# The first router group and half of the first shared step moved into attention's end, with row tiles 4 to 7 prepared there

## The edit

In the last full body of attention, PE also does the router's product for group 0 (half of it after turning the last values, half after turning the last attention rows) and turns row tiles 4 and 5; ScalarE normalizes tiles 4 to 7 there and VectorE splits tiles 4 and 5. After the last output projection, PE computes the first half of `up(0)`. The results stay in four PSUM banks (`lead.products`) placed over `b_rt` and later `c_fc`. The feed-forward block begins with the copy of the router's result, then turns tiles 6 and 7. Some SBUF places are exchanged so that the new early writes lie over free memory.

```diff
...
 
+            def lead_turn_later(t):
+                pe.wait_ge(lead.xn_done, t + 1)
+                pe.wait_ge(e_done, B * HP + 1)
+                for m in range(KT):
+                    last = nc.tensor.transpose(lead.products[:, 2 + t % 2, m * P:(m + 1) * P], lead.xn[1][:, t % 4, m * P:(m + 1) * P], ident[:, :])
+                last.then_inc(lead.tx_done, 1)
+
+            def lead_router(parts):
+                if 0 in parts:
+                    pe.wait_ge(mx_done, B * HP + 1)
+                    pe.wait_ge(lead.gwl_done, 1)
+                    pe.wait_ge(lead.xl_done, 4)
+                for m in parts:
+                    matmul3(nc, lead.products[:, 1, :], (lead.gwh[:, m, :], lead.gwl[:, m, :]), (lead.xh[0][:, m, :], lead.xl[0][:, m, :]),
+                            m == 0, m == KT - 1)
+
+            def lead_up():
+                pe.wait_ge(lead.w_done, 1)
+                for m in range(KT):
+                    o = slice(m * P, (m + 1) * P)
+                    matmul3(nc, lead.products[:, 0, :], (lead.w[0][:, 0, o], lead.w[0][:, 1, o]), (lead.xh[0][:, m, :], lead.xl[0][:, m, :]),
+                            m == 0, m == KT - 1)
+
             def body(b, live):
...
                     if isinstance(b, int) and b == B and i == 10:
-                        pe.wait_ge(lead.xl_done, 4)
+                        lead_router((0, 1))
                     for d, q in quads(i, live, LAGV):
...
                                 use(b + d, what, n, parts)
+                    if isinstance(b, int) and b == B and i == 11:
+                        lead_router((2, 3))
+                    if isinstance(b, int) and b == B and i == 12:
+                        lead_turn_later(4)
+                        lead_turn_later(5)
 
             bodies(pe, body)
+            lead_up()
 
...
                             lead_low(i - 6)
+                        if i == 14:
+                            lead_low(4)
+                            lead_low(5)
                     for step, what, n in ENDS:
...
                 over(dve)
-                dve.wait_ge(frstd_done, 2)
-                nc.vector.scalar_tensor_tensor(out=lead.shift_by[:, 0:4], in0=fmean[:, 0:4], scalar=-1.0, in1=frstd[:, 0:4],
+                dve.wait_ge(frstd_done, 4)
+                nc.vector.scalar_tensor_tensor(out=lead.shift_by[:, 0:8], in0=fmean[:, 0:8], scalar=-1.0, in1=frstd[:, 0:8],
                                                op0=ALU.mult, op1=ALU.mult).then_inc(lead.shift_done, 1)
...
                 dve.wait_ge(lead.xh_done, t + 1)
-                at = slice(t * P, (t + 1) * P)
-                nc.vector.tensor_tensor(lead.xl[0][:, :, at], gm[:, t % 2, :].rearrange("p (m s) -> p m s", s=P),
-                                        as_f32(lead.xh[0][:, :, at]), ALU.subtract).then_inc(lead.xl_done, 1)
+                at = slice(t % 4 * P, (t % 4 + 1) * P)
+                turned = (gm[:, t % 2, :] if t < 4 else lead.products[:, 2 + t % 2, :]).rearrange("p (m s) -> p m s", s=P)
+                nc.vector.tensor_tensor(lead.xl[t // 4][:, :, at], turned, as_f32(lead.xh[t // 4][:, :, at]), ALU.subtract)\
+                    .then_inc(lead.xl_done, 1)
 
...
                     act.wait_ge(lead.shift_done, 1)
-                nc.scalar.activation(lead.xn[0][:, t, :], X[:, t, :], ACT.Identity, scale=frstd[:, t:t + 1],
+                nc.scalar.activation(lead.xn[t // 4][:, t % 4, :], X[:, t, :], ACT.Identity, scale=frstd[:, t:t + 1],
                                      bias=lead.shift_by[:, t:t + 1]).then_inc(lead.xn_done, 1)
...
                 act.wait_ge(lead.tx_done, t + 1)
-                nc.scalar.copy(lead.xh[0][:, :, t * P:(t + 1) * P], gm[:, t % 2, :].rearrange("p (m s) -> p m s", s=P))\
-                    .then_inc(lead.xh_done, 1)
+                at = slice(t % 4 * P, (t % 4 + 1) * P)
+                turned = (gm[:, t % 2, :] if t < 4 else lead.products[:, 2 + t % 2, :]).rearrange("p (m s) -> p m s", s=P)
+                nc.scalar.copy(lead.xh[t // 4][:, :, at], turned).then_inc(lead.xh_done, 1)
 
...
                         values_out(b + d, q)
+                    if isinstance(b, int) and b == B and i == 9:
+                        for t in range(4, 8):
+                            lead_normal(t)
+                    if isinstance(b, int) and b == B and i == 13:
+                        lead_high(4)
+                        lead_high(5)
 
...
             groups = {}
-            for name in ("xh1", "xh0", "xl0", "xh2", "xh3", "xl1", "xl2", "xl3"):
+            for name in ("xh3", "xh0", "xl0", "xh2", "xh1", "xl1", "xl2", "xl3"):
                 groups[name] = sb(view, name, [P, KT, C], FP32R)
             sb(view, "gap", [P, KT * P * 2])
-            for g in range(NT // 4):
+            for g in (0, 3, 2, 1):
                 groups["xn%d" % g] = sb(view, "xn%d" % g, [P, 4, C])
             self.xh, self.xl, self.xn = ([groups["%s%d" % (k, g)] for g in range(NT // 4)] for k in ("xh", "xl", "xn"))
+        with nc.psum_tensor("c_lead", [P, 4, C], FP32) as products:
+            self.products = products
         self.raw_in = [nc.alloc_semaphore("c_raw_in%d" % k) for k in range(3)]
...
             pool.wait_ge(scattered, 16 * 2 * NT)
-            pool.wait_ge(rl_done, G)
+            pool.wait_ge(rl_done, G - 1)
             fetch(0)
...
 
-            shifts(4, NT - TB)
+            shifts(8, NT - TB)
             for t in range(TB):
...
             nc.vector.tensor_scalar(var[:, NT - TB:NT], mv[:, :, 1], EPS, None, ALU.add).then_inc(var_done, 1)
-            low_x(4, 8)
+            low_x(6, 8)
             for n in range(3):
...
             def logits_out(g):
-                act.wait_ge(rl_done, g + 1)
+                if g:
+                    act.wait_ge(rl_done, g)
                 if g:
                     act.wait_ge(rt_done, g)
-                nc.scalar.copy(lg[:, :], rl[:, :]).then_inc(lg_done, 1)
+                nc.scalar.copy(lg[:, :], rl[:, :] if g else lead.products[:, 1, :]).then_inc(lg_done, 1)
 
...
                     act.wait_ge(hl_done, n - 1)
-                nc.scalar.activation(s[:, n % 2, :], fc[:, n % 2, 0, :], ACT.Silu).then_inc(s_done, 1)
+                nc.scalar.activation(s[:, n % 2, :], fc[:, n % 2, 0, :] if n else lead.products[:, 0, :], ACT.Silu).then_inc(s_done, 1)
 
...
 
-            act.wait_ge(shift_done, 2)
-            normalize(4, 6)
             logits_out(0)
-            high_x(4, 6)
-            normalize(6, 8)
             high_x(6, 8)
+            act.wait_ge(shift_done, 2)
             for n in range(3):
...
             def router(g):
-                if g == 0:
-                    pe.wait_ge(gwl_done, 1)
-                else:
-                    pe.wait_ge(lg_done, g)
+                pe.wait_ge(lg_done, g)
                 pe.wait_ge(xl_done, 4 * g + 4)
...
 
-            router(0)
-            transpose_x(4, 6)
             for n in range(3):
-                up(n, (0,))
+                if n:
+                    up(n, (0,))
+                else:
+                    pe.wait_ge(lg_done, 1)
                 transpose_x(6 + 4 * n, 8 + 4 * n)
```

More of the change, by code:

```diff
@@ L2266, in product_out @@
                 nc.scalar.copy(ye[:, n % 2, :], ey[:, n % 2, :]).then_inc(ye_done, 1)
+            logits_out(0)
+            high_x(6, 8)
             act.wait_ge(shift_done, 2)
-            normalize(4, 6)
-            logits_out(0)
-            high_x(4, 6)
-            normalize(6, 8)
-            high_x(6, 8)
             for n in range(3):
```

## What the kernel has to compute

```python
x = x + attn(layernorm(x))                    # retention
x = x + xattn(layernorm(x), ctx, pos, pos)    # cross attention, 32 heads of 16
xf = layernorm(x)                             # 2048 rows of 512: what the change prepares
router = xf @ gate_w.T                        # 8 experts; kept as f32 split in two parts
probs = softmax(router); top_p, top_i = top_k(probs, 2)
h = silu(xf @ expert_fc1[e].T) * (xf @ expert_fc2[e].T)      # E = 8, 352 wide
y = sum_e combine[:, e] * (h @ expert_proj[e].T)
s1, s2 = xf @ shared_fc1.T, xf @ shared_fc2.T                 # 1408 wide
shared = (silu(s1) * s2) @ shared_proj.T
x = x + y + sigmoid(xf @ shared_gate_w.T) * shared
```

## The kernel as it stood

| | |
|---|---|
| median of 3 runs | 1384.25 us (1378.92 to 1385.75) |
| profiled execution: its own time, its span | 1384.43 us, 1382.6 us |
| granted TensorE clock, mean | 0.99 |
| PE busy | 1325.1 us (96%), 8442 matmuls |
| DVE, ACT, POOL busy | 821.8, 486.8, 517.0 us |
| chain that ended last, PE's share | 44% |

### Its profile

One profiled execution on the slowest core, in us unless ns is written; L12 is line 12 of the kernel. 1 busy time (PEld: TensorE's weight loads), 2 busy tenths in 40 slices (PEclk: granted clock), 3 DMA queues, 4 the chain that ended last, 5 costly groups with the idle time before them and its releaser, 6 DMA issues. The chain is left out here.

```text
span 1382.6 us, 24123 instructions
## 1 busy us (share of the span) xinstructions
PE 1325.1 (96%) x8442; PEld 1067.7 (77%) x8442; DVE 821.8 (59%) x1495; ACT 486.8 (35%) x764; POOL 517.0 (37%) x370
## 2 busy tenths in 40 slices
PE   7999999998799999999889999999999999999998
PEld 5777788876666777677458788888888898899987
DVE  6766667788788888888643556555531222222238
ACT  4222333334366565665556111111101232232321
POOL 1122222235543344344042008541133686565065
PEclk9999999999899999999899999999999999999999
DMA  7993000002755555456300003240010544443257
GB/s 258 321 322 111 0 0 0 0 9 85 203 169 154 166 161 146 138 167 176 101 3 22 23 24 143 86 149 23 23 39 0 191 141 142 142 162 121 77 183 243
DMA packets 85035, 159.83 MB, mean 116 GB/s; under 512 B 8576, under 2 KB 61952, under 8 KB 81536
## 3 DMA queue, kind: packets, MB, share of 16 engines
q1 hardware_dynamic: 78688, 124.19, 28.6%
q0 software_dynamic: 6272, 34.61, 6.9%
HBM read 109.22 MB, written 69.47 MB: 129 GB/s over the span
## 5 line engine op out<-in xcount | busy, mean ns | idle before, releaser
L1526 ACT ACTIVATE b_pf<-b_rt,b_zero 128x1024 f32<-128x1024 f32 x128 | 142.9, 1116 | 120.8 <-PE b_rt L1197 120.4
L1366 DVE TENSOR_REDUCE b_mx<-b_rt 128x4 f32<-128x1024 f32 x128 | 156.3, 1221 | 36.1 <-PE b_rt L1185 35.6
L2071 DVE SCALAR_TENSOR_TENSOR residual<-c_yp,c_shared,residual 128x512 f32<-128x512 f32 x128 | 92.3, 745 | 104.8 <-PE c_yp L43 100.7
L41 PE MATMUL c_fc<-c_xh,c_w 128*128 128x512 f32 x352 | 137.7, 391 | 0.0
L43 PE MATMUL c_fc<-c_xh,c_w 128*128 128x512 f32 x352 | 137.1, 389 | 0.0
L42 PE MATMUL c_fc<-c_xl,c_w 128*128 128x512 f32 x352 | 137.0, 389 | 0.0
L2236 ACT ACTIVATE c_s<-c_fc 128x512 f32<-128x512 f32 x44 | 26.3, 598 | 227.9 <-PE c_fc L43 216.8
L41 PE MATMUL c_fc<-c_ring,c_xTl 128*128 x312 | 105.3, 338 | 1.1 <-DVE c_xTl L2076 0.7
L2085 DVE TENSOR_TENSOR c_hTl<-c_eh,c_hTh 128x384 fp32r<-128x384 f32 x39 | 21.8, 558 | 136.8 <-ACT c_hTh L2260 136.8
L43 PE MATMUL c_fc<-c_ring,c_xTh 128*128 x312 | 100.5, 322 | 0.0
L42 PE MATMUL c_fc<-c_ring,c_xTh 128*128 x312 | 100.5, 322 | 0.0
(11 more groups left out here) (418 smaller groups left out, 3482.3 us busy)
## 6 DMA issues: line engine op xcount, KB each, us to landing
weights_b<-b_pack SPq DMA_DIRECT2D x128, 200.0 KB
c_eraw<-in_c_we POOLq DMA_DIRECT2D x8, 2176.0 KB, 9.9
b_pack<-b_hi SPq DMA_DIRECT2D x56, 256.0 KB, 2.5
c_rows_in<-in_b_ctx SPq DMA_DIRECT2D x39, 256.0 KB, 9.7
c_rows_out<-in_b_ctx SPq DMA_DIRECT2D x39, 256.0 KB, 10.0
c_xe<-c_rows_in SPq DMA_DIRECT2D x39, 256.0 KB
c_rows_out<-c_ye SPq DMA_DIRECT2D x39, 256.0 KB
c_wraw<-in_c_ws SPq DMA_DIRECT2D x11, 768.0 KB, 4.2
```

What stands on the lines that cost most here:

```text
L41: nc.tensor.matmul(out, ll, rh, start=start, stop=False)
L1366: nc.vector.tensor_reduce(out=mx[:, :, 2 * p:2 * p + 2].rearrange("p t e -> p e t"), in_=rt[:, 0:2, :].rearrange("p e (t s) -> p e t s", s ...
L1526: nc.scalar.activation(pf[:, s:s + 2, :], rt[:, 2:4, :], ACT.Exp, scale=XD ** -0.5, bias=zero[:, :]).then_inc(e_done, 1)
L2071: nc.vector.scalar_tensor_tensor(out=X[:, t, :], in0=yp[:, (n * 4 + k) % 3, :], scalar=shared[:, t:t + 1], in1=X[:, t, :], op0=ALU.mult, o ...
```

## Forecast, written ahead of the run

PE was taken to bound both sides of the boundary: 5.7 us saved behind less 2.1 ahead is 3.6, or 2.0 where the low clock stays; taken as 3, so 1381.3 us, range 1376.5 to 1385.5.

## On the chip

The edit hardly moved the run time (-0.21%).

| | before | after |
|---|---|---|
| median | 1383.08 us (20 runs) | 1380.22 us (20 runs, 1376.85 to 1384.51) |
| ratio, 95% interval | 1 | 0.9979 (0.9971 to 0.9988) |
| profiled execution: time, span | 1384.43 us, 1382.6 us | 1377.38 us, 1375.6 us |
| PE busy in it | 1325.1 us | 1321.9 us |

The change saves 2.9 us, by the interval 1.7 to 4.0. The two profiled spans differ by 7.0 us, which is more than the change makes: the executions were already 1.47 us apart before they reached it. So the traces are compared over two stretches with a common start, a group of logits matmuls that PE reaches after a wait of 0.30 us (702.39 us before, 700.92 after). Stretch A ends at the first turned router logits, stretch B at the start of the fourth copy of them into `c_L`. Of the 7.0 us, 3.0 lie in stretch B and 2.5 behind it.

The account below looks back on a forecast made before the run.

Parts of the forecast that it names:

- What bounds: Both sides of the attention/feed-forward boundary: PE bounds them, so only work moved into gaps or run at a better clock is gained.
- Behind the boundary: Start of the feed-forward: router group, turning of two tiles and half an up step leave; 4.4 of 10.1 us stay, 5.7 off.
- Ahead of it: Attention's end: added router matmuls (2.8 us) and transposes (1.0); projection starts at 718.1 instead of 716.2, feed-forward 2.1 us later.
- The low clock: Attention's last projection: first eight matmuls stood 0.43 us apart after PE's idle stretch; with gaps filled they may keep 0.23.
- All later work is PE's and simply shifts: After the feed-forward's start: all later work is PE's and only shifts, so the 3.6 us sum (2.0 at low clock) stays.
- the forecast's terms without it: Both sides of the boundary: the saving forecast for the case where the low clock stays, 2.0 us in place of 3.6.

## Afterwards

### Why the prediction was right in the sum, and where some of its steps missed

The forecast was 1381.3 us, 3 less than the 1384.25 known then for the kernel before; the median came out at 1380.22 us, 2.9 less (1.7 to 4.0) than the 1383.08 of 20 runs. The range, 1376.5 to 1385.5 us, held the kernel before too, so that the time falls into it says little about the mechanism. Two stretches of the traces say more. Both begin at the same group of PE's matmuls in attention's end; the first ends where the feed-forward's first router logits are turned, the longer one at the fourth copy of such logits. Point by point:

**What bounds.** PE was taken to bound both sides of the boundary between attention and the feed-forward, so that only work moved into its idle time counts. The runs bear this out. The main cause of the gain is PE work that moved into PE's own gaps ahead of attention's last projection: router group 0 and the turning of two tiles, 12 matmuls and 8 transposes. With these moved and the half step left where it was, the first stretch took 28.61 us in place of the 30.8 of the kernel before at full clock, 2.2 less, and the kernel took 1379.61 us, a ratio of 0.9976 (0.9961 to 0.9992), as fast as the whole change at 0.9979. With the half step alone moved the stretch took 32.04 us and the kernel 1384.10 us, 1.0004 (0.9987 to 1.0021). The 2.2 us are shown by the traces; that all of the gain in time comes from there is not, as said below.

**Behind the boundary** 5.7 us were to fall away, with 4.4 of 10.1 left. After, ScalarE's first instruction of the feed-forward started at 724.85 us and the turned logits at 729.17: 4.3 us. Right.

**Ahead of it** the projection was to start 1.9 us later, because ScalarE's cast of the attention rows would come late, and the feed-forward 2.1 later. Counted from the common group of matmuls, the projection started 15.22 us after it in place of 13.85, 1.4 later: the four normalizations took 2.93 us and ScalarE's cast began at 714.10, in time for PE, which went into the projection without a wait. ScalarE's first instruction of the feed-forward came 23.93 us after that group in place of 22.39, 1.5 later. So from that group to the first turned logits the change saved 4.15 us between the two profiled executions, where the sum had 3.6.

**The low clock** was taken as a property of the kernel before: its projection had begun at half clock (7.28 us for 24 matmuls, mean granted clock 0.77) and was to keep full clock once the gaps were filled. It did, at 5.72 us and 1.00. But two further profiled executions of the kernel before, with the same waits, had full clock there too, and so had the one with the half step alone moved. In those two of the kernel before the stretch took 30.86 and 30.82 us, so what the change saves without any low clock is 30.8 less 28.25, or 2.6 us, up to the first turned logits. PE's waits there fell from 0.78 + 1.06 + 1.20 to 0.91, which is 2.1 of it; the overlap of back-to-back matmuls (0.39 us long, 0.23 apart), lost once at each gap, is 0.3 more by my estimate. The other 1.6 us come only where the low clock would have struck. The Trainium skill ("TensorE: Matmul & The Clock Gate", Part 1) says of the half-rate matmuls at a kernel's start that their number varies from run to run. The three executions, one low and two full, show that in the middle of this kernel, too, the same code can meet either clock.

**"All later work is PE's and simply shifts"** is the step that failed. By the fourth copy of the router's logits the saving was 3.0 us in place of 4.15. The shorter start of the feed-forward moved VectorE's subtraction `c_hl` (two inputs in SBUF) from after GpSimd's subtraction for weight slice 2 into it: it took 3.99 us in place of 0.69 and ended only when GpSimd's had, the split of the next tiles stood behind it, and PE waited 0.76 us for that. With GpSimd's split made to start later and nothing else changed, `c_hl` took 0.69 us, the wait was gone, the stretch was 1.1 us shorter and the kernel took 1379.34 us, 0.9969 of before (0.9951 to 0.9987); the times of the two can't be told apart. The Trainium skill ("SBUF — State Buffer", SBUF: two separate sides) says that VectorE with two SBUF inputs and a GpSimd instruction that reads SBUF take one port pair in turn, each for its whole instruction; the 3.99 us beside GpSimd's 3.51 agree, and so does that `c_s`, which has one input in PSUM, kept its 0.69 us beside GpSimd's subtraction (730.20 us, in the run without the half step).

So the sum held by luck: two misses offset each other, 0.6 us too little saved ahead and 1.1 given back later that it didn't have, and a clock gain of 1.6 us was entered that two of three executions don't have. What the change gives without any low clock is 1.5 us (58.3 less 56.84, to the fourth copy), where the forecast's terms without it make 2.0; against an execution that had it the gain is 3.0. The measured 2.9 lies at the upper end of that. The mean granted clock was 0.9887 over 20 executions after and 0.9872 over 34 before, these from the experiments' chip; over 1380 us that is 4.1 us less at half clock, worth at most half of it, 2.1 us. Over these and the experiments' executions, a mean clock lower by 0.001 went with 0.7 us more in the same kernel (a line fitted to 101 executions), which makes it 1.0 us by estimate. Fixed part and clock part together, 2.5 us, come within the interval of the measured gain, but where in the kernel the clock differed in the unprofiled runs stays open.

One run shows that this account isn't complete. With the gaps filled by work that nobody uses, the first stretch was 1.4 us longer than that of the kernel before at full clock (32.27 against 30.8), and still the kernel took 1381.03 us, 0.9984 of before (0.9969 to 0.9999). Far behind the boundary, PE's wait for the rows that DMA fetches for the experts differed between profiled executions: 2.2 to 2.3 us in the three of the kernel before, 1.5 after, 3.0 with the half step left in place, 0.9 with GpSimd's split later, 0.8 with the half step alone, 0.3 in this run. Whether the edits have a part in that, or chance alone, no run shows, so a microsecond or two of a difference between two kernels can come from there.

The half step itself is nearly worthless here, and the traces show why: it took 0.36 us off the first stretch (28.61 to 28.25), since it trades a boundary wait of 1.2 us for one of 0.9, and it moved `c_hl` fully into GpSimd's subtraction (3.99 us held, 2.04 without it), which cost 0.76 us on the longer stretch. Alone it was of no use at all: PE then waited 1.5 us for tiles that ScalarE normalizes in the feed-forward, and both stretches were 1.2 us longer than in the kernel before at full clock.

### What to carry to other kernels

Work moved ahead of a boundary paid here by the bound engine's idle time that it filled, not by its own length: 3.7 us of matmuls and transposes bought 2.2 us by filling waits of 0.8 and 1.1 us and freeing the start of the next block; the next 2.7 us, moved where PE had little idle time, bought nothing. After such a shift, look at what now runs side by side, above all two-input VectorE instructions against GpSimd's. Before a low clock is entered in a sum, profile the unchanged kernel two or three times: one execution here showed 1.6 us that the next two didn't have. And look at the waits far from the change before two times are compared: a wait for DMA ranged from 0.3 to 3.0 us between these executions, as much as the whole gain.

### What the runs showed of the hardware that wasn't expected

- With the same waits of PE ahead of it, the same 24 matmuls ran in 7.28 us at a mean granted clock of 0.77 in one execution and in 5.7 us at 1.00 in two others.
- How long `c_hl` was held depended on how much of GpSimd's subtraction was left when it came: it ended 0.6 us after GpSimd's both times, held to 3.99 us where it came 0.1 us behind it and to 2.04 us where it came 2.0 us behind it.
